# Gated linear attention: the decay matrix of a chunk from running sums spread by DMA

### What is the reference?

```python
H, DK, DV, GATE_NORM = 8, 128, 32, 16.0
q = (x @ Wq).reshape(B, S, H, DK)
k = (x @ Wk).reshape(B, S, H, DK) * DK ** (-0.5)
v = (x @ Wv).reshape(B, S, H, DV)
alpha = jax.nn.sigmoid((x @ Wg + bg) / GATE_NORM)
def step(state, inp):
    qt, kt, vt, at = inp
    state = at[..., None, None] * state + kt[..., None] * vt[:, :, None, :]
    return (state, jnp.einsum('bhk,bhkv->bhv', qt, state))
...
og = jax.nn.sigmoid(x @ Wog)
return out * og @ Wo
```

### What was edited?

The running sums of the log decays are computed for a whole batch by one more small matmul, stored to DRAM, and read back by DMA onto all partitions (`grow`, four broadcasts a batch) and onto the 32 rows of every head (`eT`, eight a batch). POOL adds a matrix that is very negative above the diagonal (`hide`) to a chunk's rows, and ScalarE takes the exponential of each head with the negated sum of the row's token as bias. `eT` is exponentiated in place. The matmul that built the exponents and the transposes of `eT` are gone, and the scores have four PSUM banks where they had two. The scaling of both layer norms moves from VectorE to ScalarE, with a shift that VectorE computes.

```diff
-        TURNS = (("hT",), ("y3", "gates"), ..., ("v0", "v1", "og0", "og1"), ("y2", "eT0", "eT1"))
+        TURNS = (("hT",), ("y3", "gates"), ..., ("v0", "v1", "og0", "og1"), ("y2",))
+        def score_ps(k):
+            return ps[:, 4 + k % 4, :]
+        def sums_rows(par):
+            return dram["s"].rearrange("b r l -> (b r l)")[par * L * G_HEADS:(par + 1) * L * G_HEADS].rearrange("(c h t) -> c h t", h=G_HEADS, t=P)
# SyncE, new
+                def row(b, par, c):
+                    since(sp, S["arg_ready"], b * SLOTS + 2 * (c - 1))
+                    sp.dma_start(grow[:, c % 2, :, :]..., sums_rows(par)[c].rearrange("h t -> (h t)").partition_broadcast(P)).then_inc(S[f"grow_in{c % 2}"], 16)
+                def step(b, par):
+                    sp.wait_ge(S["gT_ready"], b + 1)
+                    sp.dma_start(sums_rows(par).rearrange("c h t -> (c h) t"), gT[:, :]).then_inc(S["gT_stored"], 16)
+                    sp.wait_ge(S["gT_stored"], b * 16 + 16)
+                    row(b, par, 0)
+                    since(sp, S["o_ready"], (b - 1) * TPB)
+                    for hh in range(HALF):
+                        for hf in range(2):
+                            sp.dma_start(eT[hh * G_DV:(hh + 1) * G_DV, par, hf, :]..., sums_rows(par)[:, hf * HALF + hh, :].partition_broadcast(G_DV)).then_inc(S[f"eT_in{par}"], 16)
+                    for c in range(1, TPB):
+                        row(b, par, c)
# POOL
-                def decays(b, par, k):
-                    pool.wait_ge(S["logdec_ready"], b + 1)
-                    since(pool, S["dec_ps"], b * SLOTS + k - 1)
-                    nc.gpsimd.tensor_tensor(lmask[:, k % 2, :, :], upto[...], logdec[...], ALU.mult).then_inc(S["lmask_ready"], 1)
                 def causal(b, k):
-                    pool.wait_ge(S["decay_exp"], b * SLOTS + k + 1)
-                    nc.gpsimd.tensor_tensor(decay[:, k % 2, :, :], decay[:, k % 2, :, :], upto[...], ALU.mult).then_inc(S["decay_ready"], 1)
+                    c, hf = k // 2, k % 2
+                    if hf == 0:
+                        pool.wait_ge(S[f"grow_in{c % 2}"], b * 32 + (c // 2) * 16 + 16)
+                    since(pool, S["score_ready"], b * SLOTS + k - 3)
+                    nc.gpsimd.tensor_tensor(decay[:, k % 4, :, :], grow[:, c % 2, group(hf), :], hide[...], ALU.add).then_inc(S["arg_ready"], 1)
# ScalarE
-                def decays(b, k):
-                    act.wait_ge(S["dec_ps"], b * SLOTS + k + 1)
-                    since(act, S["score_ready"], b * SLOTS + k - 1)
-                    nc.scalar.activation(decay[:, k % 2, :, :]..., ps[:, 4 + k % 2, :], ACT.Exp).then_inc(S["decay_exp"], 1)
+                def decays(b, par, k):
+                    c, hf = k // 2, k % 2
+                    act.wait_ge(S["arg_ready"], b * SLOTS + k + 1)
+                    for hh in range(HALF):
+                        head = hf * HALF + hh
+                        ins = nc.scalar.activation(decay[:, k % 4, hh, :], decay[:, k % 4, hh, :], ACT.Exp, bias=nsum[:, par, c * G_HEADS + head:c * G_HEADS + head + 1])
+                    ins.then_inc(S["decay_ready"], 1)
+                def normalise(k, b, ready, dst):
+                    act.wait_ge(S[f"shift{k}_ready"], b + 1)
+                    for c in range(TPB):
+                        ins = nc.scalar.activation(dst(c), X[:, ds(b * TPB + c, 1), :]..., ACT.Identity, scale=rstd[k][:, c:c + 1], bias=shift[k][:, c:c + 1])
+                    ins.then_inc(S[ready], 1)
+                def row_decays(b, par):
+                    act.wait_ge(S[f"eT_in{par}"], (b - par) * 64 + 128)
+                    nc.scalar.activation(eT[:, par, :, :], eT[:, par, :, :], ACT.Exp).then_inc(S["eT_ready"], 1)
...
-                            nc.scalar.activation(erows[...], bank[:, 0:TPB * G_HEADS].unsqueeze(2).to_broadcast([P, TPB * G_HEADS, G_DV]), ACT.Exp).then_inc(S["edec_ready"], 1)
+                            nc.scalar.copy(gT[:, :], bank[0:TPB * G_HEADS, P:2 * P]).then_inc(S["gT_ready"], 1)
+                            nc.scalar.activation(nsum[:, par, :], bank[:, 0:TPB * G_HEADS], ACT.Copy, scale=-1.0)
# TensorE
+                            ins = nc.tensor.matmul(bank[0:width, P:2 * P], logdec[:, hp, :, :]..., upto[:, :], start=True, stop=True, skip_group_check=True)
-                            for c in range(TPB):
-                                ins = nc.tensor.transpose(bank[:, c * P:(c + 1) * P], erows[:, c, i * P:(i + 1) * P], ident[:, :])
                 def begin(b, par, k):
-                    nc.tensor.matmul(ps[:, 4 + hf, :], after[:, :], lmask[:, hf, :, :]..., start=True, stop=True).then_inc(S["dec_ps"], 1)
...
-                    since(pe, S["score_ready"], b * SLOTS + k - 1)
-                    nc.tensor.matmul(ps[:, 6 + hf, :], hT[...], zT[...], start=True, stop=True).then_inc(S["score_ps"], 1)
+                    since(pe, S["score_ready"], b * SLOTS + k - 3)
+                    nc.tensor.matmul(score_ps(k), hT[...], zT[...], start=True, stop=True).then_inc(S["score_ps"], 1)
# VectorE
-                        link(layer_norm_apply(dve, lambda c: X[:, b * TPB + c, :], lambda c: h[:, par, c, :], mv[0], rstd[0]))
+                        negative_shift(0, b)
-                        link(layer_norm_apply(dve, lambda c: X[:, b * TPB + c, :], lambda c: h4[:, c, 0:D], mv[1], rstd[1]))
+                        negative_shift(1, b)
...
-                        if 2 <= k <= 4 and exists(b - 1):
-                            tail(b - 1, k - 2, end)
-                        if k == 7 and exists(b - 1):
-                            tail(b - 1, 3, end)
-                        if 5 <= k <= 7 and exists(b + 2):
-                            begin(b + 2, par, k - 5, front)
+                        if k in (2, 3, 5, 7) and exists(b - 1):
+                            tail(b - 1, (2, 3, 5, 7).index(k), end)
+                        if k in (4, 5, 7) and exists(b + 2):
+                            begin(b + 2, par, (4, 5, 7).index(k), front)
```

More of the change, by code:

```diff
@@ L1558, in gated_phase @@
         stats, mv = [sb(f"stats{k}", [P, TPB, 6]) for k in range(2)], [sb(f"mv{k}", [P, TPB, 2]) for k in range(2)]
-        var, rstd = [sb(f"var{k}", [P, TPB]) for k in range(2)], [sb(f"rstd{k}", [P, TPB]) for k in range(2)]
+        var, rstd, shift = ([sb(f"{n}{k}", [P, TPB]) for k in range(2)] for n in ("var", "rstd", "shift"))
         qk = sb("qk", [P, G_HEADS, D])
@@ L1565, in gated_phase @@
         gate, gneg, gexp, glog = (sb(n, [P, TPB, G_HEADS]) for n in ("gate", "gneg", "gexp", "glog"))
-        logdec, edec = sb("logdec", [P, 2, TPB, G_HEADS]), sb("edec", [P, 2, 3, TPB, G_HEADS])
-        erows = sb("erows", [P, TPB, G_HV])
-        lmask, decay, score = (sb(n, [P, 2, HALF, P]) for n in ("lmask", "decay", "score"))
+        logdec, edec = sb("logdec", [P, 2, TPB, G_HEADS]), sb("edec", [P, 2, 2, TPB, G_HEADS])
+        gT, nsum = sb("gT", [TPB * G_HEADS, P]), sb("nsum", [P, 2, TPB * G_HEADS])
+        grow = sb("grow", [P, 2, G_HEADS, P])
+        hide = sb("hide", [P, P])
+        decay, score = sb("decay", [P, 4, HALF, P]), sb("score", [P, 2, HALF, P])
         vw = sb("vw", [P, G_HV])
@@ L1576, in gated_phase @@
         names = ("qk_ps qk_ready h4_ones front_step gate_step out_step tail_step var0_ready var1_ready rstd0_ready rstd1_ready h_ready hT_ps hT_ready gates_ps gate_read gneg_ready gexp_ready "
-                 "glog_ready logdec_ready z_ps z_ready sums_ps edec_ready v_ps v_ready og_ps og_exp og_capped og_log og_ready eT_ps eT_ready lmask_ready dec_ps decay_exp decay_ready score_ps score_ready "
+                 "glog_ready logdec_ready z_ps z_ready sums_ps edec_ready v_ps v_ready og_ps og_exp og_capped og_log og_ready gT_ready gT_stored grow_in0 grow_in1 eT_in0 eT_in1 eT_ready shift0_ready shift1_ready raw0_ready raw1_ready hide_ready arg_ready decay_ready score_ps score_ready "
                  "vw_ready state_ps state_ready out_ps o_ready y_ps y_read h4_ready h4_kept cov_ps cov_ready").split()
@@ L1583, in gated_phase @@
         intra, inter = (ps[:, 2, i * 2 * P:(i + 1) * 2 * P].rearrange("p (g t) -> p g t", t=P) for i in range(2))
-        TURNS = (("hT",), ("y3", "gates"), ("z0", "z1"), ("y0", "z2", "z3"), ("sums", "z4", "z5"), ("y1", "z6", "z7"), ("v0", "v1", "og0", "og1"), ("y2", "eT0", "eT1"))
+        TURNS = (("hT",), ("y3", "gates"), ("z0", "z1"), ("y0", "z2", "z3"), ("sums", "z4", "z5"), ("y1", "z6", "z7"), ("v0", "v1", "og0", "og1"), ("y2",))
         ORDER = [name for slot in TURNS for name in slot]
@@ L1608, in read @@
             return {"hT": (S["hT_ready"], o + 1), "gates": (S["gate_read"], o + 1), "z": (S["z_ready"], o * G_HEADS + i + 1), "sums": (S["edec_ready"], o + 1),
-                    "v": (S["v_ready"], o * 2 + i + 1), "og": (S["og_exp"], o * 2 + i + 1), "eT": (S["eT_ready"], o * 2 + i + 1), "y": (S["y_read"], o * TPB + i + 1)}[kind]
```

(116 more changed lines are left out.)

### Where does the old version spend its time?

The page is one execution under the profiler, slowest core; times in us unless marked ns, Lnnn a source line. Parts: engine busy times, 40 slices in busy tenths (PEclk is TensorE's granted clock), DMA queues, the critical chain, the costliest instruction groups (busy, mean ns, idle before and its releaser), DMA issues. The chain is left out here.

```text
span 1631.5 us, 30843 instructions
## 1 busy us (share of the span) xinstructions
PE 1379.2 (85%) x9857; PEld 974.1 (60%) x9857; DVE 1235.2 (76%) x3688; ACT 989.6 (61%) x2012; POOL 958.1 (59%) x655
## 2 busy tenths in 40 slices
PE   4774899989994998887999999967888888888887
PEld 2552466656663676564455454535777777777776
DVE  5984677757666888833576667564999999999996
ACT  3562777757773444343444444412888888888885
POOL 2662344424341233331655555544999999999997
PEclk7996999989997879986999999986999999999999
DMA  7001000000001000002000000000000000000000
GB/s 253 1 1 65 2 2 2 2 3 2 1 2 41 26 27 14 0 1 97 1 1 1 1 0 0 1 1 0 3 5 6 5 3 5 5 3 5 5 4 9
DMA packets 18533, 24.67 MB, mean 15 GB/s; under 512 B 3252, under 2 KB 13876, under 8 KB 18040
## 3 DMA queue, kind: packets, MB, share of 16 engines
q1 hardware_dynamic: 17272, 22.88, 4.2%
q10 hardware_dynamic: 1152, 0.41, 0.1%
HBM read 21.07 MB, written 2.21 MB: 14 GB/s over the span
## 5 line engine op out<-in xcount | busy, mean ns | idle before, releaser
L2270 POOL TENSOR_TENSOR e_pair<-e_ex 128x1024 f32<-128x1024 f32 x256 | 480.9, 1932 | 14.5 <-ACT e_ex L2305 14.5
L2479 DVE SCALAR_TENSOR_TENSOR e_share<-e_pair,e_best,e_ps 128x1024 f32<-128x1024 f32 x256 | 320.9, 1274 | 4.3 <-ACT e_ps L2313 3.5
L2313 ACT ACTIVATE e_ps<-e_pair,e_norm 128x1024 f32<-128x1024 f32 x256 | 281.8, 1117 | 53.7 <-DVE e_share L2479 33.9
L2388 PE MATMUL e_ps<-ident,e_share 128*128 128x128 f32 x2048 | 253.5, 275 | 16.0 <-DVE e_share L2479 14.1
L2388 PEld LDWEIGHTS e_ps<-ident,e_share 128*128 128x128 f32 x2048 | 229.4, 141 | 40.3 <-DVE e_share L2479 22.9
L662 POOL TENSOR_TENSOR b_prob<-b_prob,b_rec 128x1024 f32<-128x1024 f32 x64 | 121.1, 1893 | 212.1 <-DVE b_rec L901 212.1
L1681 POOL TENSOR_TENSOR d_decay<-d_decay,upto_rows 128x512 f32<-128x512 f32 x64 | 85.0, 1328 | 126.1 <-ACT d_decay L1727 126.0
L680 ACT ACTIVATE b_prob<-b_ps,b_nmax 128x256 f32<-128x256 f32 x256 | 117.4, 471 | 3.0 <-DVE b_nmax L895 2.9
L1727 ACT ACTIVATE d_decay<-d_ps 128x512 f32<-128x512 f32 x64 | 38.2, 597 | 111.8 <-PE d_ps L1859 111.8
L895 DVE TENSOR_REDUCE b_nmax<-b_ps 128x4 f32<-128x1024 f32 x64 | 77.9, 1217 | 34.8 <-PE b_ps L819 26.4
L1095 POOL TENSOR_TENSOR c_prob<-c_prob,c_rec 128x1024 f32<-128x1024 f32 x16 | 30.3, 1892 | 95.1 <-DVE c_rec L1452 95.1
(11 more groups left out here) (350 smaller groups left out, 3272.3 us busy)
## 6 DMA issues: line engine op xcount, KB each, us to landing
c_score<-token_scores SPq DMA_DIRECT2D x8, 512.0 KB, 3.6
BC<-mod_rows SPq DMA_DIRECT2D x1, 2560.0 KB, 9.1
BC<-mod_rows SPq DMA_DIRECT2D x1, 2304.0 KB, 10.0
X<-in_x SPq DMA_DIRECT2D x8, 256.0 KB, 6.5
out<-e_y SPq DMA_DIRECT2D x32, 64.0 KB, 1.5
e_wq_rows<-in_e_wq SPq DMA_DIRECT2D x1, 1024.0 KB, 7.0
e_wqT_rows<-in_e_wqT SPq DMA_DIRECT2D x1, 1024.0 KB, 8.2
w_qkv_l_rows<-in_w_qkv_l SPq DMA_DIRECT2D x1, 768.0 KB
```

Source lines behind the costliest of these rows:

```text
L2270: nc.gpsimd.tensor_tensor(pair[:, h % PAIR_SLOTS, :].rearrange("p (i j) -> p i j", j=NKEYS), ex[:, c % 2, 0, h, :].unsqueeze(2).to_broadca ...
L2313: nc.scalar.activation(scaled_ps(h), pair[:, h % PAIR_SLOTS, :], ACT.Copy, scale=norm[:, c % 2, h:h + 1]).then_inc(S["share_ready"], 1)
L2388: ins = nc.tensor.matmul(g_ps[:, e, :], share[:, h % SHARE_SLOTS, e * P:(e + 1) * P], ident[:, :], is_transpose=True, start=(h == 0 and e ...
L2479: dve.scalar_tensor_tensor(out=share[:, h % SHARE_SLOTS, :], in0=pair[:, h % PAIR_SLOTS, :], scalar=best[:, c % 2, h, TOPK - 1:TOPK], in1= ...
```

### What were the times without the change?

| | us |
|---|---|
| median of 3 runs | 1629.96 (1628.34 to 1637.19) |
| the profiled execution's own time | 1633.3 |
| its span in the trace | 1631.5 |
| gated stage in the trace, its setup from 748 on | 748 to 1101 |
| its eight batches, first to last causal mask | 776 to 1086 |
| busy in the whole span: TensorE / VectorE / ScalarE / POOL | 1379.2 / 1235.2 / 989.6 / 958.1 |

### Did it help?

New time over old: 0.9713, so faster.

| | before | after |
|---|---|---|
| median of the runs, us | 1631.27 (1628.34 to 1637.19, 4 runs: the three shown before and one more) | 1581.52 (1581.22 to 1594.66, 4 runs) |
| ratio, 95% interval | | 0.9713 (0.9680 to 0.9746) |
| span of the profiled execution | 1631.5 | 1579.9 |
| setup of the stage, to the first score product on VectorE | 29.4 (747.8 to 777.2) | 31.3 (742.0 to 773.3) |
| eight batches, first to last score product | 309.2 (777.2 to 1086.4) | 260.2 (773.3 to 1033.5) |

The kernel became faster by 2.9%. Within the stage, the gain lies in the eight batches: 49.0 us less between the first and the last score product. The setup grew by 1.9 us and the end by 0.8, so that the stage gained 46.3 us. In this pair of profiles the stage also begins 5.8 us earlier after the change.

A forecast was written before the change was run, and what follows sets the result against it. The prediction took TensorE's throughput to bound the gated stage: 7.6 us less work a batch, 61 us in all, four fifths of it, 49 us, showing, start about unchanged, giving 1581 us, from 1560 to 1610 in 8 of 10 cases.

The forecast's parts named there:

- TensorE's throughput is the bound of the stage: In the gated stage's eight batches, TensorE was busy 171.7 of 186 us, so its throughput was taken as the bound.
- TensorE's work falls by 61 us: Per batch: decay matmuls 6.9 us and transposes 1.1 go, added product costs 0.4; 7.6 us less, 61 in all.
- Four fifths of that show: Of the 61 us taken off TensorE, four fifths count, as the engines work in order and wait for each other.
- The 49 us as a sum: The whole forecast gain: four fifths of TensorE's 61 us, 49 us, giving 1581 us.
- The start of the stage is about unchanged: The gated stage's start, ahead of its eight batches, was expected to stay about the same.
- VectorE and POOL have room: In the batches VectorE loses 3.9 us of scaling each, POOL every slot's mask product; both were said to have room.
- ScalarE goes from about 15 to 20 us a batch: Exponentials in 32 pieces cost 8.3 us instead of 4.8; with eight scaling pieces, 15 becomes 20 of some 31 us.
- The round trip through DRAM and broadcasts worth five of 512 KB a batch fit beneath it: Decays' DRAM round trip, then five broadcasts on one queue at 5.0 us each: 25 us, hidden beneath the batch.
- The way to a slower kernel: Broadcasts landing at 9.4 us set the pace, 47 us a batch: 1696 us; slower by over 0.5% had chance 0.07.

### Why was the prediction right?

The main cause of the gain is the work that TensorE lost. Put back into the changed kernel as matmuls and transposes whose results are overwritten, it took the kernel from 1581.5 to 1629.6 us, where the kernel before takes 1631.

- *TensorE's throughput is the bound of the stage.* Right. It was busy for 286 of the 309 us of the batches. Cutting its decay matmul (the one that built the exponents) from 512 to 128 columns in the kernel before, with every handover between the engines and the load of the others kept, gave 1602.3 us, where the kernel before took 1633.8 beside it. And neighbouring batches with the same work took 41.3 and 39.9 us in the kernel before, 38.3 and 34.0 in the kernel after, where TensorE's granted clock was 0.96 and 1.00, and 0.87 and 1.00.
- *TensorE's work falls by 61 us.* Nearly: its busy time in the batches fell by 56.6 us.
- *Four fifths of that show, because the engines work in order and wait for each other.* Right in kind and size for TensorE's own work. With all of it put back, TensorE was busy for 54.5 us more and the batches took 44.1 more, 81%; with the decay matmul alone put back or cut, three quarters showed (36.1 of 48.4 us, 26.4 of 35.5). The whole change gained 49.0 us for 56.6, 87%: the 4.9 us above the 44.1 come from something else, which the prediction put at nothing.
- *The 49 us as a sum.* The batches gained exactly that, but less of TensorE's work went than was counted, and the 4.9 us made up for it. Two small errors cancelled, and that is luck.
- *The start of the stage is about unchanged.* It is 1.9 us longer, and its end 0.8, which leaves 46.3 us for the stage. The ratio of 0.9713 puts the gain at about 47 us of 1631, from 41 to 52; that the median fell within one us of the forecast is closer than the measurement can tell.
- *VectorE and POOL have room, so that only TensorE's work was counted.* Right for VectorE. The kernel before with only the layer norms' scaling moved to ScalarE took 1637.8 us (ratio 1.0025, from 1.0001 to 1.0050), though it freed 30.6 us of VectorE; moving it back in the kernel after took 1583.8. POOL's lighter load wasn't changed by itself; what it gave lies within the 4.9 us.
- *ScalarE goes from about 15 to 20 us a batch, and has room for it.* The size was too small: it went from 15.9 to 22.1 (127.4 and 176.9 us over eight batches). A piece of 128 columns was put at 0.26 us, from the slope between two larger operations. The exponential with a bias read for each partition takes 390 ns, and four in a row 1.26 us, so 0.315 each; the scaling, with both scale and bias read so, takes 483 ns. The Trainium skill's page "ScalarE: Activation LUTs", section "What ACT_TABLE_LOAD costs", states about 280 ns and 0.833 ns a column for an operation with a bias read for each partition, and some 93 ns for each such operand; estimates by these figures are 387 and 480 ns for 128 columns, and this trace agrees. Nor was the work quite free, though ScalarE is busy for only 177 of the 260 us. The exponentials cost nothing that shows, as VectorE's product of scores and decays waited for them for next to nothing (0.2 us in 160). But TensorE waited 5.6 us for the copy of `v` that ScalarE now makes behind the scaling; with the scaling back on VectorE this wait was gone, and one for VectorE grew by 7.3 us instead.
- *The round trip through DRAM and broadcasts worth five of 512 KB a batch fit beneath it.* Right: a row's 512 KB landed in 3.9 us at the median and 4.9 at most, against the 5.0 that was counted, and the fifth, which is eight transfers of 64 KB, in 3.0 each; VectorE's score product didn't wait for them beyond those 0.2 us. The way to a slower kernel, landings of 9.4 us that set the pace, didn't come about.

Open is what gave the last 4.9 us of the batches: the score product's shorter wait for POOL's mask (10.1 us before), the scores' four PSUM banks in place of two, or the clock (0.97 in the batches of the kernel before, 0.98 with TensorE's work put back). No run separated them, and by the kernel's time they can't be told from nothing (ratio 0.9986, from 0.9969 to 1.0003).

### What carries over to other kernels?

Where one engine is busy for over nine tenths of a stage, as TensorE was here for 286 of 309 us, count what a change takes off that engine and expect a little less than all of it; here three quarters to four fifths of TensorE's own work showed. To test such a claim, put the lost work back with its result overwritten: the other engines stay as they are, and the time says whose work it was. Compare the granted clock of the stretches before you compare their times: a batch with the same work took 34.0 us at 1.00 and 38.3 at 0.87.

The round trip through DRAM cost nothing that shows: POOL, which has four buffers to run ahead in, waited 20.6 us in 160 for it, and the score product 0.2. No run took the buffers away. Work for an engine with room isn't free in the same way when something that the bound engine needs stands behind it in that engine's order, as the copy of `v` does here behind the scaling (5.6 us).

### What did the runs show of the hardware?

- Small operations of ScalarE are dear by their operands: 128 columns took 390 ns with a bias by partition and 483 with scale and bias by partition, where 512 columns with constants took 597.
- VectorE's operations with both operands from SBUF take longer when POOL is already at work. In the kernel before, the product of the second layer norm's `h` with its broadcast row (128x512) took 1.52 us in the six batches in which POOL had begun a mask product shortly before it, and 0.68 and 0.69 us in the two in which POOL was idle. With the scaling back on VectorE in the kernel after, the sum that follows this product took from 1.64 to 1.78 us four times, each time begun 0.04 to 0.19 us after a POOL operation; once POOL began 0.03 us after it, and it took 0.69. The Trainium skill's "GPSIMD Engine Reference", section "1. Specifications", says that POOL shares its SBUF interfaces with VectorE and contends with operations of two SBUF inputs; this trace agrees. The slow sums cost the kernel no more than its measurement tells (1583.8 us against 1581.5).
